# Linear attention's projections as three fp32r products, with the running means in three pieces

## The edit

The projections' fp32 matmuls become three fp32r ones each (high x high, low x high, high x low). ScalarE makes the high parts of the folded weights and of z, GpSimd the low parts, with the weights' low part after the split of expert 4 and z's around the splits of experts 5 and 6. On VectorE the scan moves behind unit 6 and the running means, now in three pieces, behind unit 7; weighing of expert 1 follows them.

```diff
-        LQ, LK, UB, UTb = sb("LQ", [P, 3 * R]), sb("LK", [P, 4 * R]), sb("UB", [P, D]), sb("UTb", [R + E + 1, D])
+        UB, UTb = sb("UB", [P, D]), sb("UTb", [R + E + 1, D])
+        L, Lh, Ll = sb("L", [P, 6 * R]), sb("Lh", [P, 7 * R], F32R), sb("Ll", [P, 7 * R], F32R)
+        zh, zl = sb("zh", [P, TOK], F32R), sb("zl", [P, TOK], F32R)
...
# ScalarE, folded()
-                S.activation(LQ[:, :], bank[6][:, 0:3 * R], ACT.Copy)
-                S.activation(LK[:, 0:3 * R], bank[6][:, 3 * R:6 * R], ACT.Copy)
-                S.activation(LK[:, 3 * R:4 * R], w["xt"], ACT.Copy)
+                S.activation(L[:, :], bank[6][:, 0:6 * R], ACT.Copy)
+                S.activation(Lh[:, 0:6 * R], bank[6][:, 0:6 * R], ACT.Copy)
+                S.activation(Lh[:, 6 * R:7 * R], w["xt"], ACT.Copy)
...
+            def z_high(c):
+                act.wait_ge(z_ready, 2 * c + 1)
+                S.activation(zh[:, cols[c]], z[:, cols[c]], ACT.Copy).then_inc(zh_ready, 1)
...
                     if c == 0 and 0 < e < E - 2:
                         high(e + 2)
+                    if c == 0 and e in (3, 4):
+                        z_high(e - 3)
...
# GpSimd
-            for e in range(3, E):
-                low(e)
+            low(3)
+            low(4)
+
+            pool.wait_ge(set2_sb, 1)
+            G_.tensor_tensor(Ll[:, 0:6 * R], L[:, :], Lh[:, 0:6 * R].bitcast(F32), ALU.subtract)
+            G_.tensor_tensor(Ll[:, 6 * R:7 * R], w["xt"], Lh[:, 6 * R:7 * R].bitcast(F32), ALU.subtract).then_inc(Ll_ready, 1)
+
+            def z_low(c):
+                pool.wait_ge(zh_ready, c + 1)
+                G_.tensor_tensor(zl[:, cols[c]], z[:, cols[c]], zh[:, cols[c]].bitcast(F32), ALU.subtract).then_inc(zl_ready, 1)
+
+            z_low(0)
+            low(5)
+            low(6)
+            z_low(1)
+            low(7)
...
# VectorE
-            def running_means():
+            def others_sums():
 
                 dve.wait_ge(gT_ps, 1)
-                dve.wait_ge(rcount_in, 16)
                 link(V.tensor_tensor_scan(zs[:, OWN:TOK], ones[:, 0:NG], bank[7][:, 3 * D:4 * D], 0.0, ALU.mult, ALU.add))
                 link(V.tensor_tensor(carry[:, 0:1], zs[:, TOK - 1:TOK], e_["flag"], ALU.mult))
-                for k, part in enumerate((slice(0, OWN), slice(OWN, TOK))):
+
+            def running_means():
+
+                dve.wait_ge(rcount_in, 16)
+                for k, part in ((0, slice(0, MID)), (0, slice(MID, OWN)), (1, slice(OWN, TOK))):
                     V.scalar_tensor_tensor(out=z[:, part], in0=zs[:, part], scalar=carry[:, k:k + 1], in1=rcount[:, part],
                                            op0=ALU.add, op1=ALU.mult).then_inc(z_ready, 1)
...
                         if u == 5:
                             routing()
                             weigh(0, 0)
+                        if u == 6:
+                            others_sums()
+                        if u == 7:
                             running_means()
+                            weigh(0, 1)
...
-                    if c * E + e >= 2:
+                    if c * E + e >= 3:
                         weigh(*((c, e - 1) if e else (0, E - 1)))
...
# TensorE
+            def project(o, at, high, low):
+                mm(o, Lh[:, at:at + 2 * R], high, True, False)
+                mm(o, Ll[:, at:at + 2 * R], high, False, False)
+                mm(o, Lh[:, at:at + 2 * R], low, False, True).then_inc(r_ps, 1)
...
-                n, xc, zc = width[c], xnT[:, cols[c]], z[:, cols[c]]
+                n, xc, zc = width[c], (xh[:, cols[c]], xl[:, cols[c]]), (zh[:, cols[c]], zl[:, cols[c]])
...
                         if c == 0:
                             pe.wait_ge(set2_sb, 1)
-                            pe.wait_ge(z_ready, 2)
+                            pe.wait_ge(Ll_ready, 1)
...
-                        mm(bank[6][:, 0:n], LQ[:, 0:2 * R], xc).then_inc(r_ps, 1)
-                        mm(bank[7][:, 0:n], LK[:, 0:2 * R], zc).then_inc(r_ps, 1)
+                        project(bank[6][:, 0:n], 0, *xc)
+                        pe.wait_ge(zl_ready, c + 1)
+                        project(bank[7][:, 0:n], 3 * R, *zc)
                     if e == R_AT[c] + 1:
                         pe.wait_ge(r_act, c * 2 + 1)
-                        mm(bank[6][0:R, 0:n], LQ[:, 2 * R:3 * R], xc).then_inc(r_ps, 1)
+                        project(bank[6][:, 0:n], 2 * R, *xc)
...
-                        mm(bank[7][:, 0:n], LK[:, 2 * R:4 * R], zc).then_inc(r_ps, 1)
+                        project(bank[7][:, 0:n], 5 * R, *zc)
```

More of the change, by code:

```diff
@@ L281, in build @@
         scan_ready, z_ready = sem("scan_ready"), sem("z_ready")
+        zh_ready, zl_ready, Ll_ready = sem("zh_ready"), sem("zl_ready"), sem("Ll_ready")
         set1_ps, set1_sb, set2_ps, set2_sb = sem("set1_ps"), sem("set1_sb"), sem("set2_ps"), sem("set2_sb")
```

## The computation

```python
xn = layernorm(x)                      # (4, 1024, 128)
Q, K = xn @ WQ.T, xn @ WK.T
invQ, invK = Q @ Winv.T, K @ Winv.T
z = cumsum(xn, axis=1) / counts        # running means
fwd_r = Q @ V_b * cumsum(K @ W_b, axis=1)
inv_r = cumsum(invK @ V_b, axis=1) * (invQ @ W_b)
tri_r = Q @ V_t * cumsum(K @ W_t, axis=1) * (z @ X_t)
out = (fwd_r @ U_b.T + counts * bias_b + alpha_bi * (inv_r @ U_b.T + counts * bias_b)
       + alpha_tri * (tri_r @ U_t.T + counts * bias_t)) / counts
x = x + out @ WO.T + experts(xn)       # top 2 of 8 experts, silu(a) * g
```

## Baseline

| what | value |
|---|---|
| time, median of 3 runs | 153.32 us (153.18 to 154.56) |
| profiled execution: its time, its span | 155.04 us, 153.3 us |
| PE busy | 137.8 us (90%) |
| DVE busy | 100.6 us (66%) |
| ACT busy | 84.0 us (55%) |
| POOL busy | 44.5 us (29%) |
| chain that ended last | PE 62%, DVE 22% |

### One profiled run, no edit

The page is one execution under the profiler, slowest core; times in us unless marked ns, Lnnn a source line. Parts: engine busy times, 40 slices in busy tenths (PEclk is TensorE's granted clock), DMA queues, the critical chain, the costliest instruction groups (busy, mean ns, idle before and its releaser), DMA issues.

```text
span 153.3 us, 3115 instructions; the slowest of 8 cores (150.4 to 153.3 us)
## 1 busy us (share of the span) xinstructions
PE 137.8 (90%) x1083; PEld 118.8 (78%) x1083; DVE 100.6 (66%) x345; ACT 84.0 (55%) x178; POOL 44.5 (29%) x76
## 2 busy tenths in 40 slices
PE   6949999789999999999995998899999998989971
PEld 4829998779699998999974897778686877677631
DVE  0397799966464777875665899768785949592121
ACT  3024695533633664226969364858665864647641
POOL 8433252503188912000476235020510113000000
PEclk9995999999999999999999569999999999999998
DMA  4999970000000000019118502011003000000002
GB/s 89 237 305 294 312 270 0 0 0 0 6 0 0 2 0 4 0 51 308 58 31 264 157 11 72 0 43 47 4 2 83 0 4 0 0 4 0 0 5 67
DMA packets 3395, 10.47 MB, mean 68 GB/s; under 512 B 650, under 2 KB 1276, under 8 KB 2996
## 3 DMA queue, kind: packets, MB, share of 16 engines
q1 hardware_dynamic: 3072, 10.17, 22.5%
q10 hardware_dynamic: 308, 0.10, 0.4%
HBM read 5.75 MB, written 0.26 MB: 39 GB/s over the span
## 4 chain that ended last, share of the span: by engine, by line
PE 62%; DVE 22%; issue 4%; DMA 4%; ACT 3%; POOL 2%; SPq 0%; DVEq 0%; ACTq 0%; POOLq 0%
PE banks L987 59%; DVE junk L934 5%; DMA x_tok<-x_dram 4%; DVE actT L854 2%; DVE qm L951 2%; PE banks L1180 2%; DVE kz L912 2%; DVE xst L731 1%; DVE x_tok L839 1%; DVE zs L796 1%; ACT experts L443 1%; DVE gt L784 1%; ACT hp L425 1%; DVE carry L798 1%; POOL ks L687 1%
## 5 line engine op out<-in xcount | busy, mean ns | idle before, releaser
L934 DVE CUSTOM_DVE_ANT_0 junk<-banks,mask 128x384 f32<-128x384 f32 x64 | 31.6, 553 | 2.0 <-PE banks L987 0.9
L515 ACT ACTIVATE sil<-banks,pack 128x384 f32<-128x384 f32 (+1 forms) x32 | 16.9, 528 | 25.3 <-PE banks L987 25.2
L987 PE MATMUL banks<-xh,W1s 128*128 128x384 f32 (+1 forms) x128 | 26.6, 331 | 1.5 <-DVE actT L854 1.4
L854 DVE SCALAR_TENSOR_TENSOR actT<-banks,pack,sil 128x384 f32<-128x384 f32 (+1 forms) x32 | 17.3, 549 | 9.0 <-ACT sil L515 8.5
L443 ACT ACTIVATE experts<-banks 128x512 f32<-128x512 f32 x32 | 18.1, 597 | 9.2 <-PE banks L987 9.0
L987 PEld LDWEIGHTS banks<-xh,W1s 128*128 128x128 f32 x128 | 20.5, 197 | 2.1 <-POOL W1s L593 1.6
L987 PE MATMUL banks<-experts,actT 128*128 128x128 f32 x160 | 20.5, 276 | 0.0
L987 PEld LDWEIGHTS banks<-experts,actT 128*128 128x128 f32 x160 | 19.6, 191 | 0.9 <-issue 0.2
L593 POOL TENSOR_TENSOR W1s<-experts,W1s 128x512 fp32r<-128x512 f32 x7 | 9.1, 1302 | 21.7 <-ACT W1s L398 21.7
L987 PE MATMUL banks<-xl,W1s 128*128 128x384 f32 (+1 forms) x64 | 15.2, 319 | 0.0
L839 DVE SCALAR_TENSOR_TENSOR x_tok<-banks,w,x_tok 128x128 f32<-128x128 f32 x40 | 11.9, 346 | 4.9 <-PE banks L987 4.6
(11 more groups left out here) (198 smaller groups left out, 241.1 us busy)
## 6 DMA issues: line engine op xcount, KB each, us to landing
experts<-experts_dram SPq DMA_DIRECT2D x8, 384.0 KB, 12.0
W1s<-kz SPq DMA_DIRECT2D x1, 1536.0 KB, 7.0
W1s<-W1s SPq DMA_DIRECT2D x1, 1536.0 KB, 7.1
pack<-pack_dram SPq DMA_DIRECT2D x1, 1028.0 KB, 15.3
W1s<-ks SPq DMA_DIRECT2D x8, 78.0 KB
pack<-pack_dram SPq DMA_DIRECT2D x1, 578.5 KB, 9.7
x_tok<-x_dram SPq DMA_DIRECT2D x1, 320.0 KB, 6.1
rcount<-rcount_dram SPq DMA_DIRECT2D x1, 320.0 KB, 12.2
```

Source lines behind the costliest of these rows:

```text
L515: S.activation(sil[:, u % 2, 0:n], bank[2 * (u % 2)][:, 0:n], ACT.Silu, bias=b1[:, j, e:e + 1]).then_inc(sil_ready, 1)
L854: V.scalar_tensor_tensor(out=actT[:, e % 2, j, 0:n], in0=bank[2 * (u % 2) + 1][:, 0:n], scalar=b1[:, 2 + j, e:e + 1], in1=sil[:, u % 2, 0: ...
L934: V.tensor_tensor_reduce(junk[:, 2 * (n % 2) + m, :].rearrange("p (k n) -> p k n", k=3), scores[:, :, m * P:(m + 1) * P], mask1[:, tile, : ...
L987: return pe.matmul(o, l, r_, start=first, stop=last, **k)
```

## Timing with the edit

The edit saved 1.1% of the run time.

| | before | after |
|---|---|---|
| median | 153.62 us, 16 runs (152.94 to 155.41) | 152.17 us, 16 runs (151.35 to 152.94) |
| profiled execution: its time, its span | 155.04, 153.3 us | 151.56, 149.8 us |
| PE busy | 137.8 us | 135.5 us |
| ACT, POOL busy | 84.0, 44.5 us | 84.9, 47.4 us |

The ratio is 0.9894, with a 95% interval of 0.9866 to 0.9921: faster by 1.6 us (1.2 to 2.1); the two medians themselves differ by 1.45 us. The forecast was 151.4 us.

The account below looks back on a forecast made before the run. In the first chunk TensorE and VectorE take turns as the limit, afterwards TensorE is the chain. Removed wait 1.4 plus projections 0.8 less new wait 0.3 gives 1.9 us saved: 151.4 us, range 150.4 to 152.7.

Parts of the forecast that it names:

- The wait for the actT: First chunk: TensorE's 1.4 us standstill until VectorE makes an actT, wholly removed by putting the seventh actT before the scan.
- VectorE's lateness: First chunk: VectorE does scan, carry and running means in one go, 27.66 to 29.65 us, before the next actT at 30.43.
- The projections: Both chunks: three fp32r products in place of each full fp32 matmul save 0.8 us together.
- a new wait for z's low part: First chunk: z's low part at 32.6 us, TensorE's arrival at 32.3, a loss of 0.3 us.
- the second chunk: Second chunk's projections: four products of two thirds the columns save about 0.25 us.
- all four products: First chunk's projections: each full fp32 matmul of 384 columns takes 0.65 us, three fp32r ones 0.51, a saving of 0.14.
- its saving of 0.55 us: First chunk's projections: four products done as three fp32r ones each save 0.55 us.
- What is won here stays: After the first chunk: TensorE is the chain without a break, so the gain lasts to the end.
- The sum: Whole kernel: 1.4 + 0.8 - 0.3 = 1.9 us gained, giving 151.4 us.

## Afterwards

### Why the prediction was right in size, and what it left out

The main cause of the gain is that VectorE makes the seventh actT before the scan, carry and running means and not behind them, at a moment when GpSimd does not hold up the running means. TensorE's stretch from the transpose of the others' sums to the first projection went from 5.90 to 4.59 us, 1.31 of the 1.98 us that the stretches sum to. With this order and GpSimd made to wait until the running means were written, the projections still in full fp32, that stretch was 4.59 us as well, and the kernel 1.11 us under before by the stretches.

The wait for the actT: forecast 1.4 us removed; measured 1.31. This term was right, and so was its mechanism: TensorE's wait for that actT, shown as 1.0 to 1.4 us of idle time on the eight cores before (by the starts of the matmuls it cost 1.30 us on core 0), is gone on all of them. The forecast put VectorE's lateness down to the order of its work alone. A part of it was GpSimd: the carry, an instruction on one column ahead of the running means, took 0.44 to 0.58 us on the eight cores before and ended within 0.02 us of a GpSimd subtraction, where it takes 0.16 us with GpSimd idle. By that difference some 0.3 to 0.4 us of the wait came from GpSimd, an estimate.

The step that was incomplete: the forecast took this term as the work of VectorE's order by itself, to be added to the others. It is not so here. With the order alone and full fp32 projections, the kernel measured 0.9987 of before (0.9945 to 1.0029), and the stretch was 4.93 us. With the splits and fp32r products alone, in the old order, it measured 1.0027 (0.9975 to 1.0078), and the stretch grew to 6.90 us. The two gains do not add because an instruction of VectorE that reads two tensors from SBUF stood still here while GpSimd subtracted. The instructions that make z, the running means, read two (the running sums and the reciprocal counts); beside a GpSimd subtraction (the making of a low part, a split) the first piece of z took 1.66 us in place of 0.61. In the changed kernel GpSimd has the weights' low part behind it by then and stands waiting for z itself, so z runs free; only the carry ahead of it is held up, for 0.73 us. In the order alone, GpSimd splits expert 5's weights at that moment; in the splits alone, the projection weights. On all cores profiled, z's first piece ended 0.41 or 0.42 us after the subtraction that ran beside it, wherever one did. The cause is shown from both sides: with the order alone and GpSimd made to wait for z, the piece took 0.61 us and the stretch 4.59, as in the whole change; with the split of expert 5 moved back beside z in the changed kernel, the piece took 1.36 us, and TensorE's wait for z's low part rose from 0.29 to 0.83 us. For the splits alone it is read from the trace; no run kept GpSimd away from z there.

By the Trainium skill, page "SBUF — State Buffer", section "Who interferes with whom", a VectorE instruction with two SBUF inputs contends with a GpSimd instruction that reads SBUF. The same section calls the shared ports an exclusive lock and says that the order of issue decides which engine blocks. These traces agree, in both directions: with the splits alone, a carry of one column took 0.78 us and ended with GpSimd's split (26.24 and 26.22 us), and a GpSimd split of 64 columns took 0.63 us beside z and 0.33 without it. An actT, which reads PSUM and one SBUF tensor, took its usual 0.61 us in the middle of a split (31.34 to 31.95 us in the changed kernel, the split from 30.72 to 32.01).

The projections: forecast 0.8 us saved and 0.3 lost to a new wait for z's low part, 0.5 net; measured 0.87 net (0.14 and 0.12 in the first chunk, 0.61 in the second). The wait was 0.29 us, as forecast. But the held carry, which the forecast did not count, made z later: the silu of the actT behind it was ready at 27.37 us and that actT began at 27.98. Whether the wait would be there without this no run tested. The mis-sized term is the second chunk, put at 0.25 us: the fp32r products as such gave 0.29, and 0.32 more came from the third product of xn having grown from 64 to 128 weight columns. In full fp32 that edit alone brought the second chunk's stretch from 6.71 to 6.39 us. The forecast priced all four products by a 128-column one. In the first chunk its saving of 0.55 us came out (0.14 and 0.12 net, and the wait of 0.29), but by luck: 0.15 of it is that width again, since the wider product alone brought the stretch from the first projection to the transposes of the routing weights from 5.62 to 5.47 us. So fp32r as such saved about 0.7 us in place of 0.8, and the width about 0.5 that no term had.

"What is won here stays": not all of it. Between the first and second transposes of layer 1's input 0.20 us is lost in the changed kernel (11.50 us against 11.30). VectorE weighs expert 6 there 1.51 us after that expert's `down` begins, before it was 1.15. Ahead of that weighing, the instructions of TensorE and VectorE in this stretch start at the same distances in both kernels, to 0.01 us (core 0 of each). VectorE's and TensorE's lines, before (core 3) and then after (core 1):

```profile
75.07 1.50 DVE L839 SCALAR_TENSOR_TENSOR x_tok<-banks,w,x_tok 128x128 f32<-128x128 f32 x4 [1.02 <-PE banks L987]
```

```profile
73.92 1.95 PE L987 MATMUL banks<-experts,actT 128*128 128x128 f32 x16
```

```profile
71.20 1.35 DVE L865 SCALAR_TENSOR_TENSOR x_tok<-banks,w,x_tok 128x128 f32<-128x128 f32 x4 [1.39 <-PE banks L1017]
```

```profile
69.69 1.95 PE L1017 MATMUL banks<-experts,actT 128*128 128x128 f32 x16
```

The loss stood in every kernel with z in three pieces, whatever the order and the products, and in none with two. Why is open: no run took the pieces alone.

The sum came out right, 1.9 us forecast, 1.98 by the stretches and 1.6 (1.2 to 2.1) by the timing, in part by luck: a larger gain in the second chunk stood against the loss behind it, and the change happened to leave GpSimd idle where its main term needs it.

### What to carry to other kernels

Before moving a VectorE instruction with two SBUF operands, look at GpSimd's timeline at its new place, and put GpSimd's work behind it if it is on the critical path: here the better order took 1.31 us off TensorE's stretch with GpSimd out of the way and 0.97 with a split beside z, and the old order with the new splits beside z added 1.00 us to it. Test the halves of a change before adding their prices; two that each measure nothing clear of the noise can be worth 1% together. And when comparing two traces, cut them at named instructions over all cores, since two cores' starts differed by more than the change.

### What was not expected of the hardware

A blocked VectorE instruction does not show as idle time with a releaser: its own duration grows (609 to 1657 ns for a piece of z), and it counts as busy. Idle times and waits of VectorE therefore hide this cost; an instruction that takes far longer than another of the same shape tells it, and so does an end that falls together with the end of a GpSimd instruction. The smallest instructions show it best: the carry of one column took 0.16 us with GpSimd idle and up to 0.80 beside a subtraction.

A full fp32 product with 64 weight columns among ones with 128 cost more than a 128-column one: 0.57 us against 0.44 for 256 columns of tokens, and 0.1 us more at each side. Three fp32r products showed no such cost (6.07 us with 64 columns against 6.10 with 128 for the stretch of the second chunk's projections).
